# A one-core vision tower with routed experts: POOL's wait for the padding rows moved from ahead of the attention pipeline to its first scatter

**Profiler page.** The page is one execution under the profiler, slowest core; times in us unless marked ns, Lnnn a source line. Parts: engine busy times, 40 slices in busy tenths (PEclk is TensorE's granted clock), DMA queues, the critical chain, the costliest instruction groups (busy, mean ns, idle before and its releaser), DMA issues.

```text
span 539.2 us, 11373 instructions
## 1 busy us (share of the span) xinstructions
PE 486.7 (90%) x3913; PEld 420.6 (78%) x3914; DVE 217.3 (40%) x727; ACT 230.6 (43%) x554; POOL 140.1 (26%) x260
## 2 busy tenths in 40 slices
PE   1998986999999989789999999999999999999930
PEld 1987984777788767676667899888899999999920
DVE  3534632687788788721111111121222222222217
ACT  2744633566666755112222233333444444444414
POOL 0000100257667757730022222121221111111110
PEclk9999997799999999969999999999999999999975
DMA  8833793001000000169555557668589989998528
GB/s 237 270 117 111 243 381 136 0 2 33 23 24 31 29 15 32 39 179 278 147 157 155 153 164 214 201 180 253 172 278 253 302 246 297 253 283 259 135 92 279
DMA packets 66474, 89.64 MB, mean 166 GB/s; under 512 B 21750, under 2 KB 35936, under 8 KB 66422
## 3 DMA queue, kind: packets, MB, share of 16 engines
q1 hardware_dynamic: 61652, 80.23, 49.9%
q0 software_dynamic: 3792, 7.42, 4.0%
q10 hardware_dynamic: 978, 1.33, 0.9%
HBM read 70.41 MB, written 18.55 MB: 165 GB/s over the span
## 4 chain that ended last, share of the span: by engine, by line
PE 78%; DMA 10%; issue 4%; DVE 3%; POOL 3%; ACT 1%; ACTq 0%; POOLq 0%; SPq 0%; DVEq 0%
PE PS L1170 28%; PE PS L1160 14%; DMA slots<-pad 5%; PE PS L786 5%; PE PS L832 4%; PE PS L1179 4%; PE PS L1189 3%; PE PS L961 3%; PE PS L789 2%; PE PS L1149 2%; PE PS L820 2%; PE PS L977 2%; PE PS L897 2%; PE PS L930 2%; PE PS L916 1%
## 5 line engine op out<-in xcount | busy, mean ns | idle before, releaser
L1170 PE MATMUL PS<-arena,W 128*128 128x128 f32 (+12 forms) x1024 | 163.6, 308 | 0.0
L1170 PEld LDWEIGHTS PS<-arena,W 128*128 128x128 f32 x1024 | 140.1, 191 | 17.3 <-issue 9.6
L769 ACT ACTIVATE arena<-PS,b12s 128x128 f32<-128x128 f32 (+12 forms) x128 | 50.9, 397 | 149.3 <-PE PS L1170 149.3
L582 POOL DMA_INDIRECT results<-arena x48 | 45.8, 954 | 239.8 <-DVE arena L1651 128.5
L1160 PE MATMUL PS<-arena,W 96*128 96x128 f32 (+12 forms) x512 | 78.0, 305 | 0.0
L1160 PEld LDWEIGHTS PS<-arena,W 96*128 96x128 f32 x512 | 69.9, 192 | 4.8 <-issue 0.4
L764 ACT ACTIVATE arena<-PS,b12s 128x128 f32<-128x128 f32 (+12 forms) x128 | 50.8, 397 | 27.5 <-PE PS L1160 20.3
L1642 DVE COPY arena<-PS 64x128 f32<-64x128 f32 (+12 forms) x32 | 10.6, 331 | 112.6 <-PE PS L1179 112.6
L832 PE MATMUL PS<-tokwT,arena 128*128 128x192 f32 x256 | 44.3, 327 | 0.9 <-issue 0.5
L832 PEld LDWEIGHTS PS<-tokwT,arena 128*128 128x128 f32 x256 | 41.2, 190 | 1.4 <-issue 0.8
L1651 DVE COPY arena<-PS 128x192 f32<-128x192 f32 (+1 forms) x32 | 14.0, 439 | 67.1 <-PE PS L1189 67.1
(11 more groups left out here) (258 smaller groups left out, 695.3 us busy)
## 6 DMA issues: line engine op xcount, KB each, us to landing
W<-in_L_ffn_W_dram SPq DMA_DIRECT2D x32, 1024.0 KB, 7.3
W<-in_L_ffn_W_dram SPq DMA_DIRECT2D x32, 384.0 KB, 4.1
slots<-pad SPq DMA_DIRECT2D x1, 9312.0 KB, 29.6
arena<-in_x_dram SPq DMA_DIRECT2D x16, 512.0 KB, 4.7
W<-in_L_ffn_W_dram SPq DMA_DIRECT2D x32, 128.0 KB
W<-results SPq DMA_DIRECT2D x3, 768.0 KB, 6.1
arena<-slots SPq DMA_DIRECT2D x10, 194.0 KB, 2.5
arena<-slots SPq DMA_DIRECT2D x19, 97.0 KB, 5.0
```

Of the source, the lines that this page charges most:

```text
L582: pool.indirect_dma_start(out=results, out_offset=bass.IndirectOffsetOnAxis(ap=xs[k % 4][0:rows, c, D:D + 1].bitcast(u32), axis=0), in_=yb ...
L769: act.activation(h2b[:, m, 0:W], PS[:, L2_BANKS[m], 0:W], ACT.Gelu, bias=b12s[:, 4 + m, k:k + 1]).then_inc(sem("g2"), 1)
L1170: ins = pe.matmul(PS[:, L2_BANKS[m], 0:W], W2[slot][:, q, m * P:(m + 1) * P], h1b[:, q, 0:W], start=(q == 0), stop=(q == 3))
```

**Timings so far.**

| what | value |
|---|---|
| time, median of 3 runs | 542.26 us (540.98 to 546.45) |
| profiled execution, its own time | 542.17 us |
| its span | 539.2 us |
| PE busy, share of the span | 90% |
| PEld, DVE, ACT, POOL | 78%, 40%, 43%, 26% |
| mean granted clock of TensorE | 0.957 |
| chain that ended last: PE, DMA, issue | 78%, 10%, 4% |
| DMA slots<-pad on that chain | 5% |

**Reference program.**

```python
h = patches(x) @ w.T + b                            # 32 x 64 x 192, from 1024 pixels each
h = concat([cls_tok, h], axis=1)                    # 32 x 65 x 192
h = h + attn(layernorm(h))                          # below
h = h + ffn(layernorm(h))
...
qkv = (norm_scale * x + norm_bias) @ W_attn + b_attn
q, k = rope(q), rope(k)
att = softmax(concat([sinks, where(causal, q @ k.T / 4, -inf)]))[..., 1:]
y = ((att @ v) @ W_proj + b_proj) * rezero
...
scores = softmax(xt @ gate_w.T); topk_w, topk_idx = top_k(scores, 2)
topk_w = topk_w / (topk_w.sum(-1) + 1e-20)
h1 = gelu(xt @ W1[e] + b1[e]); h2 = gelu(h1 @ W2[e] + b2[e])
out = (h2 @ W3[e] + b3[e]) @ Wl[e] + bl[e]          # summed over the two chosen e, with topk_w
```

**Patch.** The wait for `filled` leaves the place ahead of `pipeline` on POOL and stands in step 6, the first that has a stage G, just ahead of the waits of the first scatter. In that step it comes after POOL's work for stage E and ahead of that for stages A and C. Nothing else differs; the store and its place in SyncE's queue are the same.

```diff
@@ -464,6 +464,8 @@
                     pool.wait_ge(sem("ve2"), e + 1)
                     pool.tensor_tensor(rs2[je % 2][:, :], mv2[je % 2][:, 2:3], mhalf[:, 0:1], ALU.pow).then_inc(sem("rs2"), 1)
                 if "G" in stages:
+                    if isinstance(k, int) and k == 6:
+                        pool.wait_ge(sem("filled"), 16)
                     pool.wait_ge(sem("slot"), f + 1)
                     pool.wait_ge(sem("row"), 3 * f + 3)
                     alone(pool)
@@ -502,7 +504,6 @@
                 if isinstance(k, int) and k == 5:
                     norm1_scale(1)
 
-            pool.wait_ge(sem("filled"), 16)
             pipeline(pool, step)
```

**Effect.** Run time went down by 0.77%.

| what | after |
|---|---|
| time, median of 22 runs | 539.74 us (535.36 to 542.16) |
| the kernel before beside it, 22 runs | 542.23 us (540.16 to 547.18) |
| ratio | 0.9923, 95% interval 0.9897 to 0.995 |
| profiled execution, its own time | 538.81 us, span 537.0 us |
| mean granted clock of TensorE | 0.971 |

The change makes the kernel faster by 0.5 to 1.0%. The medians stand 2.5 us apart. The means (543.24 and 539.08 us) stand 4.2 us apart, which is what the ratio says; the single times of both kernels spread over some 7 us, so the two figures can differ by that much.

A forecast was written before the change was run, and what follows sets the result against it. The prediction saw the path from embedding to attention as a ring of short steps, its first add on POOL held by the padding store. Sum: 542.26 - 2.1 = 540.2 us, the clock adding nothing; range 536.0 to 542.8 us.

The forecast's parts named there:

- most of the 22 us wait could not be had: POOL ahead of the first add into qk: of its 22.2 us wait for the padding store, no more than 2.15 us can be won.
- the wait is worth 2.15 us: First add into qk on POOL: could start at 84.89 us, when the second half of ropes ends, not at 87.04.
- the moved wait costs nothing: POOL at k=6, five steps after the first add: reached after 110 us, well behind the store's landing at 86.98 us.
- the clock adds nothing in the likeliest case: TensorE's granted clock at the first attention steps: its low stretch ends earlier with the work, so all 2.1 us stay.
- three courses: Clock at the first attention steps: low stretch ends unchanged, about 1 us left; ends earlier, 2.1; no fall, 5 to 6.
- the middle one: Clock at the first attention steps: the low stretch ends earlier with the work, and all 2.1 us stay.
- the third: First attention steps: the clock doesn't fall, four projections take about 1.3 and not 2.56 us, some 5 to 6 us won.
- what is won is kept: Later attention steps and experts: they follow in order and keep the gain; two later clock falls can shift by a us or two.

**Why the prediction was right, and where its sum fell short.**

The kernel became faster by 0.77% (0.5 to 1.03%), 539.74 us against 542.23. The forecast was 540.2 us within 536.0 to 542.8, with a change of less than 1% as the likeliest outcome. The time and the range held. The sum behind them had one term right and one too small. That the median came within half a us of the forecast is in part luck: by the means the gain is 4.2 us, twice the 2.1 of the sum.

**The main cause.** The gain is that qk, the input of the first attention tile's transposes, reaches TensorE 2.00 us sooner, and it is paid twice: once as shorter waiting, once because TensorE's gap ahead of these transposes is shorter (0.31 us for 2.31) and the granted clock falls less often behind it. With qk made late again by two idle additions on POOL, and no wait for the store anywhere near, the kernel took as long as before (ratio 1.0004, 0.9969 to 1.0039), and its trace had the low clock again. So it is the time at which qk comes that counts, and not the wait for the store as such.

**That most of the 22 us wait could not be had: right.** POOL's wait shrank from 22.19 to 20.16 us, and VectorE's rotation, which makes the add's other inputs, took the store's place as what ended it. What can be won by taking a wait away is the distance to the input that comes next to last, not the length of the wait.

**That the wait is worth 2.15 us: nearly right, 2.00 measured.** The forecast took 84.89 us as the end of the second rotation, start plus busy time (0.61 us) of a row that merges two instructions, and let POOL start at once. In the changed kernel POOL began 0.76 us behind the start of that row.

**That the moved wait costs nothing: right.** The first scatter came at 117.60 us after, and the store, 29.60 us long and landed at 86.98 us in the trace before, ended none of POOL's waits any more. The forecast of "after 110 us" was a lower bound and held.

**That the clock adds nothing in the likeliest case: the term that was too small.** The forecast named three courses: the clock falls all the same and half the gain is lost, it recovers with the work, or it does not fall and 5 to 6 us are won. It put its sum, 2.1 us, on the middle one. Both traces of the changed kernel show the third: a granted clock of 1.00 from the first qk to the fourth, where it had been at 1.2 GHz for 13.6 us, and 17.13 us for these steps against 21.80. Together with the wait this is 6.67 us in the stretch, somewhat above the 5 to 6 forecast for that course. Over the runs it is a part of that: the time at the low clock fell from 45.1 to 41.0 us on average, and at the 34% that the traces show for the price of it, that is an estimate of 1.4 us. With the 2.00 us of the wait the estimate is 3.4 us; measured were 2.5 us (medians) to 4.2 us (means) beside the 22 runs of before, and 2.6 us by the medians, ratio 0.9953, when the changed kernel was run again.

**Wait and clock apart.** Filling TensorE's gaps of the kernel before with idle matmuls, and leaving POOL's wait for the store where it was, gave 537.81 us against 541.52 (ratio 0.9931, 0.9894 to 0.9968): about as much as the whole change, with no wait taken away. The changed kernel with its gap filled took 536.3 us (0.9894, 0.9858 to 0.9931). So with the clock kept up in both, the wait is worth 1.5 us by the medians, which is not clear of the noise; and with the wait left in, the clock is worth 3.7 us. The change gets the first and a part of the second: the time at the low clock fell by 4.1 us with it, and by 9.3 us with the gaps filled. The Trainium skill, TensorE: Matmul & The Clock Gate, Part 1 (The HAM clock gate), says that the gate's timing is free-running and doesn't start anew with the kernel; by that rule the same gap is met by a fall in some executions and not in others. The runs agree: the mean clock of a single run was 0.960 or less in 24 of 31 runs of the kernel before, in 14 of 34 of the changed kernel, in all 12 with qk late again and in none of the 22 with the gaps filled. That mean takes in later falls too; in which single runs the fall came at this gap was not traced.

**That what is won is kept: in one trace nearly, in the other in part.** Of 5.56 us at the fourth tile's add, the first trace of the changed kernel had 4.04 left at the experts' first transposes and 2.26 at the last matmul; the second had 5.53, 4.59 and 4.61. A wait of 1.7 us for one expert's load of slots is nearly all that the first trace lost in the experts, and the changed kernel with its gap filled had 4.3 us of such waits; the other four traces had none. An earlier start of the experts doesn't settle it: the kernel with its gap filled began them soonest (232.81 us), but the second trace of the changed kernel also began them sooner than the first (235.47 us against 236.02) and had no such wait. What brings these waits is open. The averages lie near the sum of the two terms and don't call for a systematic loss.

**What to carry to other kernels.**

Price a removed wait by the next input to arrive, then look at the granted clock of the stretch behind the gap. A gap of 2 us at the border between two stages cost 6.67 us in the traced stretch here, since the clock fell behind it; but it falls in some executions only, so the traced execution is one draw, and the mean clock of many runs is the number to compare. The traced execution of the kernel with the late qk, for one, took 539.03 us and that of the changed kernel 538.81, though by the medians of their runs they stand 1.6 us apart (540.55 and 538.92). Where the gap can't be closed, idle matmuls in it are worth trying: here 60 small ones brought about as much as the scheduling change (ratio 0.9931), and the change with 24 of them the lowest ratio of all (0.9894).

**What was not expected of the hardware.**

In the kernel before, the clock stayed low for 13.6 us after the fall though TensorE was busy nearly all the time from 88.1 us on, 11.91 of the 13 us from 87 to 100; in the kernel with the late qk it recovered after 10.2 us. The two gaps ahead of the fall were only 1.7 and 2.3 us long, with two transposes (0.42 us) between them. The loss from the low clock was 34% and 33% of the time at it, not half: a part of these steps runs on other engines and doesn't slow with TensorE. The addition into qk on POOL took 0.99 us at the low clock and at the full one, and the projection on TensorE 2.56 and 1.29 us.
